# A two-layer transformer with experts on eight cores: rotation partners by lane exchange, and smaller first blocks

## The diff under test

In the first layer the first sequence's keys and query are projected once. VectorE multiplies the product by cosine and by signed sine, exchanges neighbouring lanes of the second result (a stream shuffle within each 32 partitions) and subtracts. The second layer's keys, and its queries 4 and 5, are also projected once; there the biased projection is shuffled, and the products are as before. Queries 6 and 7 keep two projections. The partner weights of layer 0 move to later blocks (those of the keys to d, those of the queries to a new block v), the table of layer 0 comes as 32 rows of 1 KB, landed on every fourth partition of a zeroed buffer and spread by a shuffle, and the second layer's key partner weights are no longer sent. Block a takes the head masks, and e is split in e (tokens) and v (contexts and weights). Half of the first masked keys moves from ScalarE to GpSimd, the zeroing of the first values from VectorE to GpSimd. The warming products go from 9, 1, 2 to 6, 2, 1.

```diff
+HALF_ON_ACT = PER_ROW // 2
+
+PARTNER = [lane ^ 1 for lane in range(32)]
+FAR_PARTNER = [lane ^ (DH // 2) for lane in range(32)]
+
+EXCHANGED = (0, 4, 5)
+APART = 32 // DH
+SAME_ANGLE = [APART * (lane % DH) for lane in range(32)]
...
-    "a": (("x0", D), ("ident", 128)),
-    "b": (("ctx0", S), ("wk0", 2 * D)),
-    "c": (("rope0", 2 * 128), ("hmask", PER_ROW), ("pick", PER_ROW)),
-    "q": (("wq0", 2 * D),),
-    "d": (("x1", D), ("ctx1", S), ("identb", 64)),
-    "e": (("x2", D), ("x3", D), ("ctx2", S), ("ctx3", S), ("wv0", D)),
+    "a": (("x0", D), ("ident", 128), ("hmask", PER_ROW), ("pick", PER_ROW)),
+    "b": (("ctx0", S), ("wk0", D)),
+    "r": (("angles", 2 * 128),),
+    "q": (("wq0", D),),
+    "d": (("x1", D), ("ctx1", S), ("wk0_partner", D)),
+    "e": (("x2", D), ("x3", D), ("identb", 64)),
+    "v": (("ctx2", S), ("ctx3", S), ("wv0", D), ("wq0_partner", D)),
     "f": (("wo", 2 * D), ("wg", E), ("bg", E), ("iota", E), ("b1", E * NCH), ("b2", D)),
     "g": (("w1", E * HID),),
     "h": (("w2", E * NCH * D),),
     "i": (("fw1", F), ("fw2", FC * D)),
-    "j": (("wk1", 2 * D), ("wq1", 2 * D), ("wv1", D), ("rope1", 2 * 128), ("mask", ROWS * 2 * 64), ("bq", 2), ("bk", 2),
+    "j": (("wk1", D), ("wq1", 2 * D), ("wv1", D), ("rope1", 2 * 128), ("mask", ROWS * 2 * 64), ("bq", 2), ("bk", 1),
           ("bv", 1)),
...
-            for p in "acdfgi":
+            for p in "ardefgi":
+                if p == "r":
+                    sp.wait_ge(angles_zeroed, 1)
+                    sp.dma_start(packs[p][0:128:APART, :], t[f"pack_{p}"]
+                                 ).then_inc(loaded[p], 16)
+                    continue
                 sp.dma_start(packs[p][:, :], t[f"pack_{p}"]).then_inc(loaded[p], 16)
...
+            def mask_half(u):
+
+                if unseen(pool, loaded["a"], 16):
+                    pool.wait_ge(loaded["a"], 16)
+                if unseen(pool, k_ready, u + 1):
+                    pool.wait_ge(k_ready, u + 1)
+                at, n = slice(HALF_ON_ACT, PER_ROW), PER_ROW - HALF_ON_ACT
+                pool.tensor_tensor(K4[u][:, at, :], K[0][:, u, :].unsqueeze(1).broadcast_to([128, n, 128]),
+                                   hmask[:, at].unsqueeze(2).broadcast_to([128, n, 128]), ALU.mult
+                                   ).then_inc(k4_half, 1)
...
+                if unseen(pool, k1_partner, layer1_run(j) + 1):
+                    pool.wait_ge(k1_partner, layer1_run(j) + 1)
...
-            constants_small(); constants(0); constants(1); constants(2); constants(3); norm_eps(0, 0)
-            inverse_std(0, 0); constants(4); norm_eps(0, 1); inverse_std(0, 1); norm_eps(0, 2); inverse_std(0, 2)
+            constants_small(); constants(0); constants(1); constants(2); norm_eps(0, 0)
+            inverse_std(0, 0); constants(3); constants(4); mask_half(0); norm_eps(0, 1); inverse_std(0, 1); norm_eps(0, 2); inverse_std(0, 2)
             spread_pick(); mask_queries(0); mask_queries(1); mask_keys(2); norm_eps(0, 3); mask_keys(3)
-            inverse_std(0, 3); rotate_k1(3); mask_queries(2); mask_queries(3); constants(5); norm_eps(1, 0)
+            inverse_std(0, 3); constants(5); constants(6); rotate_k1(3); mask_queries(2); mask_queries(3); constants(7); norm_eps(1, 0)
             norm_eps(1, 1); inverse_std(1, 0); inverse_std(1, 1); ternary_round(0); gate_gap(0); gate_weights(0)
...
-                for i in range(2):
+                for i in range(2 if L == 0 and j else 1):
                     at = bank("k", j)[:, i * n * 128:(i + 1) * n * 128]
                     for b in range(n):
-                        mm = pe.matmul(at[:, b * 128:(b + 1) * 128], wk[L][:, i, :], ctxT[first + b], start=True,
+                        mm = pe.matmul(at[:, b * 128:(b + 1) * 128], wk[L][i], ctxT[first + b], start=True,
                                        stop=True, skip_group_check=True)
                 mm.then_inc(k_ps, 1)
...
-                for i in range(2):
-                    mm = pe.matmul(bank("q", u)[:, i * 128:(i + 1) * 128], wq[L][:, i, :], xnT[u % 2][:, :],
+                for i in range(1 if u in EXCHANGED else 2):
+                    mm = pe.matmul(bank("q", u)[:, i * 128:(i + 1) * 128], wq[L][i], xnT[u % 2][:, :],
                                    start=True, stop=True, skip_group_check=True)
                 mm.then_inc(q_ps, 1)
...
+                    if u == 0:
+                        if unseen(pe, k4_half, 1):
+                            pe.wait_ge(k4_half, 1)
...
-            keep_warm(9, "xn", 0); project_k(0); keep_warm(1, "xn", 0); turn_xn(0); keep_warm(2, "q", 0); project_q(0)
+            keep_warm(6, "xn", 0); project_k(0); keep_warm(2, "xn", 0); turn_xn(0); keep_warm(1, "q", 0); project_q(0)
...
+                for i in range(PER_ROW if u else HALF_ON_ACT):
                     mm = act.activation(K4[u][:, i, :], K[L][:, s, :], ACT.Copy, scale=hmask[:, i:i + 1])
                 mm.then_inc(k4_on_act, 1)
...
-                for i in range(2):
-                    mm = act.activation(kbias[j][:, i, :], bank("k", j)[:, i * n * 128:(i + 1) * n * 128], ACT.Identity,
-                                        bias=bk[:, i:i + 1])
-                mm.then_inc(k_biased, 1)
+                act.activation(kbias[j][:, 0, :], bank("k", j)[:, 0:n * 128], ACT.Identity, bias=bk[:, 0:1]
+                               ).then_inc(k_biased, 1)
...
-                for i in range(2):
+                for i in range(1 if u in EXCHANGED else 2):
                     mm = act.activation(qbias[u % 2][:, i, :], bank("q", u)[:, i * 128:(i + 1) * 128], ACT.Identity,
                                         bias=bq[:, i:i + 1])
                 mm.then_inc(q_biased, 1)
...
-            first_table(); second_queue("bqejh"); xnT_out(0); mask_keys_act(0); xnT_out(1); mask_keys_act(1); xnT_out(2)
+            first_table(); second_queue("bqvjh"); xnT_out(0); mask_keys_act(0); xnT_out(1); mask_keys_act(1); xnT_out(2)
...
-            def zero_values():
-                dve.memset(V[0][:, :, :], 0.0).then_inc(v_zeroed, 1)
+            def zero_angles():
+                dve.memset(angles, 0.0).then_inc(angles_zeroed, 1)
+
+            def spread_angles():
+
+                if unseen(dve, loaded["r"], 16):
+                    dve.wait_ge(loaded["r"], 16)
+                dve.stream_shuffle(rope0[:, :, :].rearrange("p a t -> p (a t)"), angles, SAME_ANGLE).then_inc(rope_ready, 1)
...
+                if j == 0:
+                    dve.tensor_tensor(ktmp[j][:, :, :], bank("k", j)[:, 0:128].unsqueeze(1).broadcast_to([128, 2, 128]),
+                                      rope[L], ALU.mult).then_inc(k_turning, 1)
+                    return
...
+            def partner_k():
+
+                if unseen(dve, k_turning, 1):
+                    dve.wait_ge(k_turning, 1)
+                dve.stream_shuffle(kbias[0][:, 0, :], ktmp[0][:, 1, :], PARTNER).then_inc(k_partner, 1)
...
+                if j == 0:
+                    if unseen(dve, k_partner, 1):
+                        dve.wait_ge(k_partner, 1)
+                    dve.tensor_tensor(K[L][:, 0, :], ktmp[j][:, 0, :], kbias[0][:, 0, :], ALU.subtract
+                                      ).then_inc(k_ready, 1)
+                    return
...
+            def partner_k1(j):
+                if unseen(dve, k_biased, layer1_run(j) + 1):
+                    dve.wait_ge(k_biased, layer1_run(j) + 1)
+                dve.stream_shuffle(kbias[j][:, 1, :], kbias[j][:, 0, :], FAR_PARTNER).then_inc(k1_partner, 1)
+
+            def partner_q1(u):
+                if unseen(dve, q_biased, u - B + 1):
+                    dve.wait_ge(q_biased, u - B + 1)
+                if unseen(dve, q_turning, u - 1):
+                    dve.wait_ge(q_turning, u - 1)
+                dve.stream_shuffle(qbias[u % 2][:, 1, :], qbias[u % 2][:, 0, :], FAR_PARTNER).then_inc(q1_partner, 1)
...
+                if L == 1 and u in EXCHANGED and unseen(dve, q1_partner, u - B + 1):
+                    dve.wait_ge(q1_partner, u - B + 1)
+                if L == 0 and unseen(dve, rope_ready, 1):
+                    dve.wait_ge(rope_ready, 1)
+                if L == 1 and unseen(dve, loaded["j"], 16):
+                    dve.wait_ge(loaded["j"], 16)
                 both = qbias[u % 2][:, :, :] if L else bank("q", u)[:, 0:256].rearrange("p (a t) -> p a t", a=2)
+                if u == 0:
+                    both = bank("q", u)[:, 0:128].unsqueeze(1).broadcast_to([128, 2, 128])
                 dve.tensor_tensor(qtmp[u % 2][:, :, :], both, rope[L], ALU.mult).then_inc(q_turning, 1)
+
+            def partner_q():
+
+                if unseen(dve, q_turning, 1):
+                    dve.wait_ge(q_turning, 1)
+                dve.stream_shuffle(qbias[0][:, 0, :], qtmp[0][:, 1, :], PARTNER).then_inc(q_partner, 1)
 
...
+                if u == 0:
+                    if unseen(dve, q_partner, 1):
+                        dve.wait_ge(q_partner, 1)
```

(83 more changed lines are left out.)

## The program it belongs to

```python
x = x + attention0(layernorm(x), ctx)   # rope on neighbouring lanes, 128 keys, softmax, Wo
x = x + experts(layernorm(x))           # 8 experts, top 2 of a softmax gate
x = x + attention1(layernorm(x), ctx)   # biases, rope on lanes 4 apart, window of 64
x = x + bitlinear_ffn(layernorm(x))     # ternary weights, 8-bit activations, gelu

# rope of layer 0, x of (b, h, s, d)
x1, x2 = (x[..., 0::2], x[..., 1::2])
r1 = x1 * cos - x2 * sin
r2 = x1 * sin + x2 * cos
# rope of layer 1
x1, x2 = (x[..., :half], x[..., half:])
return jnp.concatenate([x1 * cos - x2 * sin, x1 * sin + x2 * cos], axis=-1)
```

## The kernel as it stood

| what | value |
|---|---|
| time, median of 3 runs | 111.4 us (110.76 to 111.78) |
| the profiled execution | 110.94 us, span 108.8 us on the slowest core |
| TensorE busy | 98.2 us, 90% |
| VectorE busy | 72.1 us, 66% |
| ScalarE busy | 60.1 us, 55% |
| GpSimd busy | 51.2 us, 47% |
| block a, issue to landing | 128 KB, 2.1 us |
| block b | 192 KB, 4.0 us |
| block c | 132 KB, 4.4 us |
| block q | 128 KB, 5.5 us |
| block d | 160 KB, 5.6 us |
| block e | 320 KB, 7.1 us |

### Profiler output for the unedited kernel

How to read it: one execution, slowest core, us unless ns; L and a number is a source line. 1 busy time by engine, 2 the same in 40 slices (tenths; PEclk the granted TensorE clock), 3 DMA queues, 4 the chain that set the end, 5 groups by cost and what they waited for, 6 DMA issues and landing times.

```text
span 108.8 us, 2897 instructions; the slowest of 8 cores (107.9 to 108.8 us)
## 1 busy us (share of the span) xinstructions
PE 98.2 (90%) x1092; PEld 69.2 (64%) x1092; DVE 72.1 (66%) x245; ACT 60.1 (55%) x149; POOL 51.2 (47%) x101
## 2 busy tenths in 40 slices
PE   6999794989999999999999999999799899888860
PEld 2365662575777999989999959594446457431540
DVE  5328998866751605459563779998957408998850
ACT  5041627282599492263665834280586577799950
POOL 8602867008440373959750749903997007190000
PEclk9999999999999999999999999999999999999999
DMA  3998999400000000000000000000000000000012
GB/s 76 178 280 275 322 320 298 109 3 6 0 0 0 6 6 0 0 0 6 0 0 0 0 6 0 3 0 0 6 0 6 0 6 0 3 0 0 0 30 73
DMA packets 2606, 5.49 MB, mean 50 GB/s; under 512 B 288, under 2 KB 1824, under 8 KB 2336
## 3 DMA queue, kind: packets, MB, share of 16 engines
q1 hardware_dynamic: 1872, 2.88, 9.5%
q10 hardware_dynamic: 720, 2.43, 7.5%
HBM read 5.04 MB, written 0.26 MB: 49 GB/s over the span
## 4 chain that ended last, share of the span: by engine, by line
PE 49%; DVE 21%; issue 9%; POOL 9%; ACT 5%; DMA 4%; DVEq 0%; POOLq 0%; ACTq 0%
PE PS L876 12%; PE PS L891 11%; DVE nmax L1242 6%; PE PS L725 4%; PE PS L787 4%; DMA pack_b<-in_pack_b 4%; PE PS L757 3%; POOL Qmasked L496 3%; PE PS L658 2%; ACT P L1051 2%; PE PS L675 2%; DVE absmax L1428 2%; DVE stats L1177 1%; POOL fw1q L543 1%; PE PS L862 1%
## 5 line engine op out<-in xcount | busy, mean ns | idle before, releaser
L1242 DVE TENSOR_REDUCE nmax<-PS 128x8 f32<-128x1024 f32 x16 | 19.1, 1217 | 3.9 <-PE PS L725 3.8
L1092 ACT ACTIVATE hid<-PS,pack_f 128x128 f32<-128x128 f32 (+1 forms) x48 | 16.5, 404 | 8.6 <-PE PS L876 8.4
L1051 ACT ACTIVATE P<-PS 128x1024 f32<-128x1024 f32 x16 | 15.9, 1029 | 5.4 <-PE PS L768 5.4
L876 PE MATMUL PS<-xgT,pack_g 128*128 128x128 f32 (+1 forms) x96 | 16.8, 312 | 0.0
L891 PE MATMUL PS<-pack_h,hid 128*128 128x128 f32 x128 | 16.7, 276 | 0.0
L464 POOL TENSOR_SCALAR var_eps<-moments 128x1 f32<-128x1 f32 x16 | 3.6, 227 | 27.4 <-DVE moments L1182 27.2
L891 PEld LDWEIGHTS PS<-pack_h,hid 128*128 128x128 f32 x128 | 15.6, 192 | 0.2
L876 PEld LDWEIGHTS PS<-xgT,pack_g 128*128 128x128 f32 x96 | 13.8, 191 | 0.8
L725 PE MATMUL PS<-Kmasked,Q 32*128 32x512 f32 x64 | 9.1, 639 | 1.9 <-DVE nmax L1242 1.5
L473 POOL TENSOR_TENSOR rstd<-var_eps,minus_half 128x1 f32<-128x1 f32 x16 | 9.0, 568 | 0.6
L757 PE MATMUL PS<-Qmasked,K 32*128 32x512 f32 x64 | 9.0, 633 | 0.1
(11 more groups left out here) (175 smaller groups left out, 192.9 us busy)
## 6 DMA issues: line engine op xcount, KB each, us to landing
pack_g<-in_pack_g SPq DMA_DIRECT2D x1, 1024.0 KB, 13.1
pack_h<-in_pack_h ACTq DMA_DIRECT2D x1, 1024.0 KB, 16.5
pack_j<-in_pack_j ACTq DMA_DIRECT2D x1, 706.5 KB, 12.6
pack_i<-in_pack_i SPq DMA_DIRECT2D x1, 512.0 KB, 16.6
pack_e<-in_pack_e ACTq DMA_DIRECT2D x1, 320.0 KB, 7.1
fb<-in_fb SPq DMA_DIRECT2D x1, 256.0 KB, 16.3
out_x<-yout SPq DMA_DIRECT2D x4, 64.0 KB, 2.2
pack_f<-in_pack_f SPq DMA_DIRECT2D x1, 212.0 KB, 7.1
```

The source lines that it names most:

```text
L876: mm = pe.matmul(bank("hid", g, e)[:, c * n * 128:(c + 1) * n * 128], w1[:, e, c * 128:(c + 1) * 128], xgT[g][:, :, :], start=True, stop=T ...
L1051: act.activation(P[u % 4][:, 8 * p:8 * p + 8, :], bank("turned", u, p).rearrange("p (h q) -> p h q", h=8), ACT.Exp).then_inc(exp_ready, 1)
L1092: act.activation(hid[expert(g, e) % HID_BUFFERS][:, c, 0:n, :], bank("hid", g, e)[:, c * n * 128:(c + 1) * n * 128].rearrange("p (b q) -> ...
L1242: dve.tensor_reduce(nmax[:, u, 8 * p:8 * p + 8], bank("max", u, p).rearrange("p (h k) -> p h k", h=8), AX.X, ALU.max, negate=True).then_in ...
```

## Timing with the edit

Change in run time: +2.4%.

The changed kernel takes 114.5 us (median of 5 runs, 113.15 to 115.56) against 111.4: a ratio of 1.0236, 95% interval 1.0148 to 1.0323. The profiled execution took 114.61 us.

The account below looks back on a forecast made before the run. The opening was taken as bound by loads and the chain behind them, layer two by TensorE. Gains of 1.1 + 0.55 + 0.45 = 2.1 us took 111.4 to 109.3 us, range 107.8 to 111.0.

Parts of the forecast that it names:

- a gain of 1.1 us in the opening: Opening, up to the first scores: about 1.45 us sooner, of which 1.1 is kept because other sequences' loads shrink less.
- strongest way to the other side: Opening: late table, VectorE held at spreading, TensorE slow: 1.5 us lost; with 0.5 us shuffles 112.2 us; slower: 0.06.
- The sum of the opening: At the first scores: 0.8 + 0.6 + 0.3 - 0.25, about 1.45 us, with one added VectorE step on the path.
- 0.8 + 0.6 us: Opening: block b, a third smaller, lands 0.8 us sooner; the first key projection halves, 0.6 us less.
- shrink less: Loads of the other sequences shrink less than the first's, so 1.1 of about 1.45 us is kept.
- 0.55 + 0.45 us: Layer two, TensorE: last key projection halves, 0.55 us; two query projections halve, 0.45 remains after the new VectorE shuffles.
- The size of a shuffle: VectorE: each added shuffle estimated at 0.25 us, from an addition over 128x128 taking 0.29 us.

## Review

### Why the prediction was wrong

I forecast 109.3 us, at most 111.0; it came out at 114.5. The sum had a gain of 1.1 us in the opening and of 1.0 in layer two. It had no term at all for the zeroing that the change moves, and it named the fewer warming products only as a way to lose. These two turned a small gain into a loss of 3 us.

**The main cause: the zeroing of the second layer's values, moved from the first 4 us to 19.5 us.** The diff gives the first layer's values to GpSimd, and so pushes the second layer's two zeroings behind the fourth sequence's statistics, just where VectorE normalises that sequence. That move is the step that the prediction had wrong: my account of the change named only the shift of the first layer's zeroing from VectorE to GpSimd, and the sum put all of it at nothing without a reason. VectorE's normalisation, a scalar operation over f32 in SBUF, took 1.81 us instead of 0.34. The time from the third scores to the fourth went from 6.12 to 7.07 us or more, on every core. TensorE waits with it (on the slowest core it was busy for 2.26 of 4 us there, 3.71 before), and on some cores its granted clock then falls to 0.50 for 3 us and more. In the profiled executions of all kernels tried this was so on 7 of 32 cores with the 7.07 us gap and on none of 40 without; such a core needs 8.5 to 9.4 us there, and the slowest core sets the time. Shown: the kernel before with this move alone took 113.98 us against 111.23, a ratio of 1.025, as large as the whole change's 1.024; the changed kernel with the two zeroings held back until VectorE was past that step took 1.011 of before. The Trainium skill, SBUF — State Buffer, section "Who interferes with whom", says that VectorE and GpSimd lock each other out of a shared port pair when VectorE runs a scalar operation in a two-port mode, and that a reduction on trn2 never does. The trace agrees: 0.34 to 1.81 us for the normalisation, and 2.36 us for the maxima with or without a zeroing beside them.

**The second cause: fewer warming products.** The prediction had this as its strongest way to the other side, at 1.5 us together with the late table, and gave a slower kernel a chance of only 0.06. With six products ahead of block b instead of nine, TensorE was still at its lower level behind the first query's projection on 14 of 32 cores (two products of 512 columns in up to 1.06 us instead of 0.59), with nine on 2 of 40. The median of the first scores' start is 9.97 us on those 14, 8.58 on the other 18. Shown: with the zeroing held back, putting the products back to nine, one and two moved the ratio from 1.011 to 0.9965; with the zeroing left where it was, it moved it from 1.024 to 1.014. Holding the zeroing back gave 1.2 points with six products and 1.8 with nine, so the two causes are of like size, and these ratios, with intervals of up to 1.1 points to each side, do not rank them. The zeroing is called the main one because in the kernel before it alone makes as large a loss as the whole change. What part a pause before block b has in it is not shown: in the changed kernel block b landed at 3.2 to 4.6 us on the six cores at the lower level, and at 3.6 and 4.6 on the two at the upper. The Trainium skill, TensorE: Matmul & The Clock Gate, section "What's actually happening", gives 1.2 GHz for the idle and 2.4 GHz for the busy array; 512 columns in 0.43 us in the opening is the first of these.

The two causes also meet. Counted over executions with and without a profile, the mean granted clock of a core is under 0.985 on none of 360 cores with nine products and the zeroing out of the way, on 10 of 64 with six products and the zeroing out of the way, and on 28 of 96 with the zeroing at 19.5 us. So the low clocks are not the zeroing's alone; some came with the fewer products.

**The sum of the opening stood on the wrong path.** I let the first query gain what block b and the first keys gain, 0.8 + 0.6 us, and read its projection as waiting for its weights. On the slowest core before, it started at 7.43 us with the weights there since 7.08, behind the keys' projection in TensorE's list; on five of the eight cores it did start as the weights landed. In the changed kernel it waits for neither: on all eight cores it starts about 0.15 us after the normalised input has been copied, and the normalisation now stands behind the spreading of the table in VectorE's list. Block b did land sooner, at 3.61 us instead of 4.83 on the median core. But the normalisation started at 5.46 us instead of 4.74, and the query's projection at 6.92 instead of 7.07: of 1.4 us, 0.15 was left. A part of this is the zeroing again: GpSimd's zeroing of the first layer's values now runs beside the first normalisation, which took 0.97 us instead of 0.35 on all eight cores of the kernel before with the zeroing moved, and up to 0.97 in the changed one.

Then came block d. Its median landing is 8.04 us instead of 7.23 (1.74 and 1.64 for the issue, 6.3 and 5.6 to land), and both the last step of the first query on VectorE (behind the second sequence's statistics) and the first scores on TensorE (behind the second keys' projection) wait for it by the order of the lists. I had written that these loads "shrink less"; they came later, by 0.8 us. So of the 1.1 us nothing was gained: the first scores started 1.1 us later on the median core (10.13 us instead of 9.01), where in the same kernel with the later zeroing held back, an edit that does not touch the opening, they started at 9.13. With the table loaded whole, DMA moved 158 to 198 GB/s between 3 and 5 us over the eight cores, not 55 to 98, and block d landed at 6.9 us; so the 32 rows on every fourth partition slow the loads around them. In time this was worth nothing that shows: with the zeroing held back, the kernel took 1.010 of before with the whole table and 1.011 with the 32 rows. But with the whole table the end of the kernel was 0.6 us longer on the median core, which was not explained, so what the earlier loads are worth without that stays open.

**Layer two: right in direction and nearly in size.** I gave it 0.55 + 0.45 us. This part alone took 109.86 us against 110.74, a ratio of 0.992, so 0.9 us. The stages of the median core show 0.5 of it: from the fourth to the fifth scores 0.62 us are saved (39.86 to 39.24), 0.29 come back between the sixth and the seventh (5.53 to 5.82), and 0.2 are saved from the eighth to the end (27.42 to 27.21). Of the 0.29, VectorE waits 0.19 us for ScalarE's bias of query 6, which keeps its two projections; the normalisation before that query also starts 0.45 us behind the start of the sixth scores, where it was 0.13. The size of a shuffle was right: 0.29 us over 128 columns (0.25 assumed), 0.44 over 256.

What remains when both causes are gone is 0.9965 against 0.992 for layer two alone: the changed opening still gains nothing and may give back some of what layer two gains, but the two intervals (0.9934 to 0.9997 and 0.9887 to 0.9947) overlap.

### What to carry to other kernels

Price every step that a diff moves in an engine's list, also one that is "only" a fill: look which operation of the neighbour engine it will stand beside. Here two fills on GpSimd cost nothing beside VectorE's reductions out of PSUM and 1.5 us beside a scalar operation over SBUF. Before halving a load or a product, ask which operand the next critical step waits for by data and by list order; on an engine that follows a fixed list, a wait for a later load counts for everything behind it. With eight cores the slowest one sets the time, so an idle gap that costs 1 us on all can cost 3 on the one whose clock falls. And read more than one execution: the first scores of the median core moved by 1 us between two executions whose openings had the same instructions.

### What was not expected of the hardware

- A blocked operation did not get in between two zeroings of 0.98 us issued back to back: the normalisation of 19.65 us ended at 21.46, 0.07 us after the second zeroing.
- The windows view reads a granted clock of 1.00 in the whole opening, while the products take 0.43 us for 512 columns there and about half of it later. The trace holds no clock record before the step up to the upper level: its first one is at 3.7 to 7.0 us on the cores that then run the two products in 0.59 us, and at 8.4 to 12.9 us on the 16 that take longer. So for the opening only that record and the durations show the level.
- 32 rows of 1 KB beside blocks of 128 rows: 55 to 98 GB/s from 3 to 5 us over the eight cores, 158 to 198 when the table came as 128 rows. Why was not found.
